# Attention over pairs of heads, with the later pairs' projections fed into its key loop and the normed tokens kept on chip

## Chip, cores and metric
One Trainium2 chip, the same program on its 8 cores. Core c computes 2048 of the 16384 output tokens; the two cores of a batch element share its 4096 tokens as keys and each computes them all. The metric is the device time of the slowest core, in microseconds.

## The reference, cut to what matters
```python
x = x + layernorm(attn(layernorm(x)))      # x: [4, 4096, 1024], 16 heads of 64
x = x + layernorm(ffn(layernorm(x)))
def attn(x):
    q, k, v = heads(x @ qkv_w.T + qkv_b)
    a = softmax(q @ k.T / 8)
    return merge(a @ v) @ proj_w.T + proj_b
```
The ffn (a router over 8 small experts, two integration steps, a refining MLP of 1024-2048-1024) is untouched by the change. Per core attention is 16 heads x 2048 queries x 4096 keys of 64 numbers; the projections are 4096 tokens for keys and values and 2048 for queries.

## The kernel before
It is four blocks written one behind the other, each with its own program for SP (DMA issue), GpSimd, VectorE, ScalarE and TensorE, with semaphores between them and a join at each block's end.

**Projections** (the functions with pre_). Eight chunks of 512 tokens. All of qkv_w is turned on TensorE into wT at the start. For each token tile of 128 rows VectorE takes the statistics (stats, L431), ScalarE normalizes (L524), TensorE turns it (L345) and VectorE copies it into XnT (L445), which holds two chunks: tiles of chunk c+1 are made among the units of chunk c. A unit is eight matmuls of 512 columns over all 128 rows (L394, L397) into one of four PSUM banks, so that evacuation and the next unit overlap. K goes to Kst (VectorE, L470), Q to Qst (ScalarE), V to Vst (VectorE, L477); squares (L532) summed by TensorE (L370) give the norms, from which a shift per query is made (C8), so that exp needs no running maximum. SP stores every chunk's K, Q and V to DRAM (s_kt, s_qt, s_v).

**Attention** (att_). SP loads one head's keys, queries and values per head, two buffers of each (load_head, L597 to L602). Keys carry a 65th row of ones and queries the shift, so scores are matmuls over 65 rows; values carry a 65th column of ones, which yields the softmax's sum. The work is 2048 units of 128 keys x 512 queries, three to a group: scores of three banks (L706), one exp over 128x1536 (ScalarE, L755), three value matmuls (L723) accumulated over 32 key tiles in banks 6 and 7. TensorE's order is values of group n, then scores of group n+4. Every 64 units VectorE copies 65x1024 out (L777), the sum's row goes by DMA to 128x8, is inverted (L779), goes to DRAM and back as a broadcast, and one multiply (L783) writes OT. GpSimd and SP cast and scale the FFN's weights meanwhile. At the end TensorE turns proj_w (L745) and ScalarE copies it (L759).

**Head and FFN** (from L786): output projection (L834, L836), both layer norms, the spill of the turned tokens, then the FFN (L1001 to L1153 on TensorE). The change leaves them as they are.

Of the kernel before, what the change touches and what calls it, by code (L numbers as in the profile page):

```python
# [14 lines left out]
QS = 1024  # L15
# [5 lines left out]
def build_nc():  # L21
# [32 lines left out]
    s_rc = spill("s_rc", [2, QS], F32)  # L54
# [46 lines left out]
    TOP = (nc.sbuf_usable_end - 4096) // 64 * 64  # L101
    C8 = at("C8", TOK, BF16, TOP)

    wT = nxt("wT", 8 * 3072, BF16)
    XnT = nxt("XnT", 2 * 8 * 512, BF16)
    Kst = nxt("Kst", 2 * 8 * 512, BF16)
    Qst = nxt("Qst", 8 * 512, BF16)
    Vst = nxt("Vst", 2 * 4 * 1040, BF16)
    xt = nxt("xt", 8 * 1024, F32)
    xn = nxt("xn", 2 * 1024, BF16)  # L110
    wst = nxt("wst", 4 * 1024, BF16)
    sqt = nxt("sqt", 4 * 512, BF16)
    vbc = nxt("vbc", 1024, F32)
    nq2 = nxt("nq2", TOK, F32)
    sel = nxt("sel", 8 * 128, BF16)
    qkvb_pp = nxt("qkvb_pp", 24, F32)
    bst = nxt("bst", 4 * 12, F32)
    mv = nxt("mv", 8, F32)
    rs = nxt("rs", 4, F32)
    nm = nxt("nm", 4, F32)  # L120
    km = nxt("km", 9, F32)
    swt_pp = nxt("swt_pp", 1, F32)
    pidx = nxt("pidx", 4, F32)
    rowb = nxt("rowb", 128, F32)
    identf = nxt("identf", 128, F32)
    assert place[0] <= TOP, place[0]
# [10 lines left out]
    projwT = nxt("projwT", 8 * 1024, BF16)  # L137
    projb_r = nxt("projb_r", 1024, BF16)
    pwst = nxt("pwst", 8 * 1024, BF16)
    ATT = place[0]  # L140
    KTa = [nxt("KTa%d" % i, S, BF16) for i in range(2)]
    QTa = [nxt("QTa%d" % i, TOK, BF16) for i in range(2)]
    Vb = [nxt("Vb%d" % i, 2080, BF16) for i in range(2)]
    Abuf = [nxt("Ab%d" % i, 1536, BF16) for i in range(4)]
    Osb = nxt("Osb", QS, F32)
    rb = at("rb", QS, F32, TOP)
    dn = nxt("dn", 8, F32)
    rc = nxt("rc", 8, F32)
# [81 lines left out]
    def sems(*names):  # L230
        for n in names:
# [26 lines left out]
    def tr_w(k):  # L260
# [9 lines left out]
    def tr_tok(c, i):  # L270
        return 8 + i if c == 0 else (tr_x1(i) if c == 1 else 32 + 4 * (c - 2) + i)

    def wrow(k):

        return (k + 8 if k < 8 else (k - 8 if k < 16 else k)) * 128

    def pre_gpsimd(g):
        g.iota(rowb, [[1, 128]], channel_multiplier=0, allow_small_or_imprecise_dtypes=True)
        g.iota(sselb.rearrange("p (a c) -> p a c", a=8), [[1, 8], [0, 64]],
               channel_multiplier=0, allow_small_or_imprecise_dtypes=True)  # L280
        g.iota(pidx[:, 0:1], [[0, 1]], channel_multiplier=1, allow_small_or_imprecise_dtypes=True)
        g.iota(rank8, [[-1, 8]], base=8, channel_multiplier=0, allow_small_or_imprecise_dtypes=True)
        g.drain().then_inc(sem["g_iota"], 1)
        for k in range(24):
            if k >= 4:
                g.wait_ge(sem["t_tr"], tr_w(k - 4) + 1)
            g.dma_start(out=wst[:, (k % 4) * 1024:(k % 4 + 1) * 1024], in_=qkv_w[wrow(k):wrow(k) + 128, :]) \
                .then_inc(sem["d_w%d" % (k % 4)], 16)
        for k in range(16):
            g.dma_start(out=s_fw1[k].rearrange("p (c n) -> p c n", c=8),  # L290
                        in_=fw1[:, k * 128:(k + 1) * 128].rearrange("(c p) n -> p c n", p=128)) \
                .then_inc(sem["d_spw"], 16)
# [1409 lines left out]
```

## Time and profile before
| | |
|---|---|
| runs | 2418.03 us median of 3 (2415.6 to 2424.15) |
| profiled execution | 2418.26 us, span of its slowest core 2416.7 |
| spans of the eight cores | 2400.3 to 2416.7 us |
| TensorE busy | 2120.6 us (88%) |
| ScalarE busy | 1637.3 us (68%) |
| VectorE busy | 1017.7 us (42%) |
| GpSimd busy | 277.1 us (11%) |
| moved | 256.4 MB, mean 106 GB/s |

Busy time is an average over stages with different limits, and matmuls are pipelined, with ends that are modelled: their true pace is read from the starts of many in a row. Idle time of an engine that is not the bottleneck costs nothing.

### The profile page before, as it was taken

Reading aid. Unit: us, or ns where it says so; the run is one execution under the profiler, and the core shown is the slowest. Engines: PE = TensorE matmul, PEld = TensorE weight load, DVE = VectorE, ACT = ScalarE, POOL = GpSimd, SP = SyncE. Lnnn points to the kernel's source line nnn. Section 1 sums busy time; section 2 is a strip of 40 time slices with the busy share of each in tenths; the row PEclk is TensorE's granted clock in tenths of the full one; section 3 lists DMA queues with packets and bytes.
Section 4 is the critical chain, followed back from the end, with each engine's and each line's share of the span. In section 5 each row is a group of like instructions: output and inputs, shape, how many; then the busy total and the mean of one; then the engine's idle time right before and its main releaser. Section 6 shows DMA issues by size and latency. Waiting matters only on the chain. (4 is left out here: it accounts for less than half of the span.)

```text
span 2416.7 us, 35587 instructions; the slowest of 8 cores (2400.3 to 2416.7 us)
## 1 busy us (share of the span) xinstructions
PE 2120.6 (88%) x11253; PEld 1053.9 (44%) x11344; DVE 1017.7 (42%) x1432; ACT 1637.3 (68%) x1832; POOL 277.1 (11%) x317
## 2 busy tenths in 40 slices
PE   4999996999999999999999865888979797989875
PEld 3444442444444444444444433463636363645533
DVE  6433652000001000001000566677595959596870
ACT  1344334999999999999999445656556556655542
POOL 1200000110011110000000230001121202021212
PEclk9999997999999999999999987989999999999988
DMA  8995754333332222222110471023545444363546
GB/s 183 136 161 100 131 73 101 72 75 84 84 78 62 62 62 45 49 45 45 32 32 10 138 244 58 18 80 111 170 140 166 140 131 160 113 200 105 184 157 209
DMA packets 192241, 256.42 MB, mean 106 GB/s; under 512 B 80112, under 2 KB 110832, under 8 KB 191040
## 3 DMA queue, kind: packets, MB, share of 16 engines
q1 hardware_dynamic: 143536, 216.67, 33.6%
q0 software_dynamic: 48528, 37.47, 9.7%
q8 instruction: 101, 1.65, 0.3%
q14 instruction: 76, 0.62, 0.1%
HBM read 228.18 MB, written 50.59 MB: 115 GB/s over the span
## 5 line engine op out<-in xcount | busy, mean ns | idle before, releaser
L755 ACT ACTIVATE Ab<-pf 128x1536 bf16<-128x1536 f32 (+1 forms) x683 | 922.8, 1525 | 21.2 <-PE pf L723 16.9
L706 PE MATMUL pf<-QTa,KTa 65*128 65x512 bf16 x2048 | 556.3, 380 | 29.7 <-DMA QTa<-C 17.6
L723 PE MATMUL pf<-Ab,Vb 128*65 128x512 bf16 x2048 | 554.6, 380 | 10.8 <-DVE Osb L777 10.8
L1257 ACT ACTIVATE T<-pf 128x512 f32<-128x512 f32 x480 | 261.5, 605 | 106.7 <-PE pf L1090 41.6
L723 PEld LDWEIGHTS pf<-Ab,Vb 128*65 128x65 bf16 x2048 | 226.1, 111 | 242.7 <-issue 23.8
L706 PEld LDWEIGHTS pf<-QTa,KTa 65*128 65x128 bf16 x2048 | 160.0, 96 | 336.4 <-issue 246.4
L777 DVE COPY Osb<-pf 65x1024 f32<-65x1024 f32 x32 | 39.1, 1221 | 601.3 <-PE pf L723 601.3
L1153 PE MATMUL pf<-ring,hrT 128*128 128x512 bf16 x510 | 137.8, 396 | 50.3 <-DMA ring<-s_fw 49.3
L394 PE MATMUL pf<-XnT,wT 128*128 128x512 bf16 x748 | 178.2, 382 | 3.3 <-DVE XnT L445 1.3
L1085 PE MATMUL pf<-CW,HL 128*128 128x512 bf16 x458 | 138.6, 412 | 19.5 <-ACT T L1257 17.5
L532 ACT ACTIVATE sqt<-Kst 128x512 bf16<-128x512 bf16 x64 | 40.3, 629 | 155.9 <-DVE Kst L470 144.3
L1090 PE MATMUL pf<-CW,HG 128*128 128x512 bf16 x466 | 134.6, 392 | 0.9
L1001 PE MATMUL pf<-intT,ring 128*128 128x256 bf16 x1024 | 116.2, 275 | 13.3 <-ACT intT L1227 8.4
L783 DVE TENSOR_TENSOR OT<-Osb,rb 64x1024 bf16<-64x1024 f32 x32 | 39.0, 1218 | 192.2 <-DMA rb<-s_rc 192.2
L397 PE MATMUL pf<-wT,XnT 128*128 128x512 bf16 x500 | 114.8, 379 | 1.7 <-DVE wT L445 1.3
L394 PEld LDWEIGHTS pf<-XnT,wT 128*128 128x128 bf16 x768 | 74.4, 98 | 87.8 <-issue 4.8
L1001 PEld LDWEIGHTS pf<-intT,ring 128*128 128x128 bf16 x1024 | 100.2, 99 | 27.6 <-issue 15.5
L1153 PEld LDWEIGHTS pf<-ring,hrT 128*128 128x128 bf16 x512 | 48.9, 99 | 121.6 <-issue 69.3
L1257 ACT ACT_TABLE_LOAD x64 | 82.1, 1283 | 14.9 <-PE pf L1082 14.0
L1597 POOL TENSOR_TENSOR FO<-FO,XB 128x1024 f32<-128x1024 f32 x16 | 70.7, 4420 | 154.1 <-ACT FO L1296 154.1
L1085 PEld LDWEIGHTS pf<-CW,HL 128*128 128x128 bf16 x480 | 48.5, 103 | 87.2 <-issue 42.8
L1210 ACT ACTIVATE hrT<-pf,fb_pp 128x256 bf16<-128x256 f32 x128 | 52.8, 471 | 48.3 <-PE pf L1001 48.2
(228 smaller groups left out, 2483.3 us busy)
## 6 DMA issues: line engine op xcount, KB each, us to landing
ring<-s_fw SPq DMA_DIRECT2D x384, 256.0 KB, 5.0
xt<-xb SPq DMA_DIRECT2D x32, 512.0 KB, 15.5
s_v<-Vst SPq DMA_DIRECT2D x8, 1040.0 KB, 15.7
Vb<-s_v SPq DMA_DIRECT2D x16, 520.0 KB, 7.6
s_kt<-Kst SPq DMA_DIRECT2D x8, 1024.0 KB, 9.4
KTa<-s_kt SPq DMA_DIRECT2D x16, 512.0 KB, 7.0
rb<-s_rc SPq DMA_DIRECT2D x32, 256.0 KB, 4.5
f2f<-fw SPq DMA_DIRECT2D x16, 512.0 KB, 6.6
```

Of the source, the lines that this page charges most:

```text
L394: mm = t.matmul(bank(u % 4), wTv[:, kc, e0:e0 + 128], XnTv[:, c & 1, kc, :], start=kc == 0, stop=kc == 7)
L397: mm = t.matmul(bank(u % 4), XnTv[:, c & 1, kc, (v // 2) * 128:(v // 2 + 1) * 128], wTv[:, kc, 2048 + (v % 2) * 512:2560 + (v % 2) * 512], ...
L706: mm = t.matmul(bank(u % 6), KTa[bi][0:65, kt * 128:(kt + 1) * 128], QTa[bi][0:65, q0:q0 + 512], start=True, stop=True)
L723: mm = t.matmul(bank(6 + hf)[0:65, :], Vbv[:, kt, :], Abuf[n % 4][:, u % 3 * 512:u % 3 * 512 + 512], start=kt == 0, stop=kt == 31)
L755: a.activation(out=Abuf[n % 4][:, 0:w], in_=bank(3 * (n % 2), 3)[:, 0:w], func=AF.Exp, scale=0.125) \
L1001: mm = t.matmul(ps, weights(kc), rhs[kc], start=kc == 0, stop=kc == last)
L1085: t.matmul(ps, HLv[it][:, c, tok], CWv[:, c, cols], start=c == 0, stop=False)
L1090: mm = t.matmul(ps, HGv[it][:, c, tok], CWv[:, c, cols], start=False, stop=c == 3)
L1153: mm = t.matmul(bank(4 + hf), hrTv[:, i, b * 128:(b + 1) * 128], ring[:, base + hf * 512:base + hf * 512 + 512], start=False, stop=i == 15)
L1210: a.activation(out=dst, in_=pf[0:parts, tile_at[n]:tile_at[n] + 256], func=AF.Gelu, bias=bias) \
L1257: a.activation(out=TS[slot][:, hf * 512:(hf + 1) * 512], in_=bank(n % 4), func=func) \
L1597: q.tensor_tensor(FO[B % 2], FO[B % 2], XB, ALU.add)
```

## The change
The projections and attention become one block.

The first part makes all normed, turned tokens and keeps them (XnT, 8x4096). Per chunk of 512 tokens TensorE turns four tiles, which ScalarE copies (turned), waits for all of them, and then computes only what the first pair of heads needs (K, Q) and values for the first two pairs. VectorE evacuates these units, takes the next chunk's statistics among them, and computes the centre (center) after the last.

Attention then runs over 8 pairs of heads, 128 steps p each: 4 query blocks of 512 x 32 key tiles. A step has two score matmuls of 64 rows (head A on partitions 0 to 63, head B on 64 to 127), one exp over 128x1024 whose bias is a shift per query block, and four value matmuls: the 128 keys are cut into row halves, and each half of each head is a matmul of 64 rows x 128 columns, of which 64 columns are ones. The halves are placed so that two matmuls in a row use different row halves and different banks; the second two wait for the first two (t_av1).

Between them up to four pieces of one unit of the next pair are fed (fed, spread). A K, Q or V unit has 16 pieces of two matmuls of 256 columns, a row half each; an N unit sums squares for the shift; W and P units turn a weight tile. All units share banks 6 and 7, so the first piece of each waits for VectorE's evacuation of the one before (v_e), and piece 8 for piece 7 (t_cr). At each end of 32 steps VectorE lifts 128x1024, at step 3 inverts two tiles of 64x512 (invert), at step 6 scales, at step 9 adds the bias of V and writes OT. The shift's root is a power on GpSimd. Keys, queries and values are no longer stored or loaded; the weights are loaded tile by tile through two buffers (wst), the casting of fw1 is spread over the pairs, fw2 is scaled in 34 halves, and the FFN's other weights are loaded after the last fed unit.

```diff
-    s_qt = spill("s_qt", [8, 128, TOK], BF16)
-    s_kt = spill("s_kt", [8, 128, S], BF16)
-    s_v = spill("s_v", [16, 128, 2080], BF16)
...
+    XnT = nxt("XnT", 8 * S, BF16)
+    wkq = nxt("wkq", 8 * 256, BF16)
+    wv = nxt("wv", 8 * 256, BF16)
+    Kp = [nxt("Kp%d" % i, S, BF16) for i in range(2)]
+    Qp = [nxt("Qp%d" % i, TOK, BF16) for i in range(2)]
+    Vp = nxt("Vp", 4 * 32 * 192, BF16)
+    Abuf = [nxt("Ab%d" % i, 1024, BF16) for i in range(4)]
...
+    for c in range(8):
+        if c == 0:
+            queue_unit("WK", 0, 0)
+            queue_unit("WV", 0, 0)
+            queue_unit("WV", 1, 0)
+            queue_unit("WQ", 0, 0)
+        queue_unit("K", 0, c)
+        queue_unit("V", 0, 2 * c)
+        queue_unit("NK", 0, c)
+        if c < 4:
+            queue_unit("Q", 0, c)
+        queue_unit("V", 0, 2 * c + 1)
+        if c < 4:
+            queue_unit("NQ", 0, c)
+        first_of.append(len(units))
+    for j in range(7):
+        jv = j // 2 * 2 + 2
+        queue_unit("WK", j + 1, 0)
+        queue_unit("WQ", j + 1, 0)
+        for i in range(13):
+            if i < 12:
+                queue_unit("K" if i < 8 else "Q", j + 1, i % 8)
+            if i in (1, 2) and j % 2 == 0 and jv < 8:
+                queue_unit("WV", jv + i - 1, 0)
+            if 3 <= i < 11 and jv < 8:
+                queue_unit("V", jv, j % 2 * 8 + i - 3)
+            if i >= 1:
+                queue_unit("NK" if i <= 8 else "NQ", j + 1, (i - 1) % 8)
+        first_of.append(len(units))
+    for k in range(8):
+        queue_unit("P", k, 0)
...
+    def spread(j):
+        at_step = 0
+        for n in range(first_of[8 + j], first_of[9 + j]):
+            for k in range(0, unit_pieces(n), 4):
+                fed[j, at_step] = (n, k, min(k + 4, unit_pieces(n)))
+                at_step += 1
+            if units[n][0] in ("NK", "NQ") and n + 1 < first_of[9 + j]:
+                at_step += 1
+        assert at_step <= 126, at_step
+
+    for j in range(7):
+        spread(j)
+    for k in range(8):
+        fed[7, 12 * k + 12] = (first_of[15] + k, 0, 1)
+
...
+        def piece(n, k):
+            kind, j, i = units[n]
+            if k == 0 and n >= 1:
+                t.wait_ge(sem["v_e"], n)
+            lo, hi = bank(6), bank(7)
...
+            elif kind in ("K", "Q"):
+                c0, kc = (0 if kind == "K" else 128), k % 8
+                if k == 8:
+                    t.wait_ge(sem["t_cr"], cross_no[n] + 1)
+                for r in range(2):
+                    s = (k // 8 + r) % 2
+                    mm = t.matmul((lo, hi)[s][:, 0:256], wkqv[64 * r:64 * r + 64, kc, c0:c0 + 128],
+                                  XnTv[64 * r:64 * r + 64, kc, i * 512 + s * 256:i * 512 + s * 256 + 256],
+                                  start=k == 0, stop=k == 15)
+                if k == 7:
+                    mm.then_inc(sem["t_cr"], 1)
...
+                m = square_no[kind[1], j, i]
+                t.wait_ge(sem["v_sq"], m + 1)
+                for r, ps in ((0, lo), (64, hi)):
+                    mm = t.matmul(ps, onesb[r:r + 64, :], sqt[m % 2][r:r + 64, :],
+                                  start=True, stop=True)
+                mm.then_inc(sem["t_u"], 1)
+
...
+        def scores(p):
+            j, qb, kt = p // 128, p // 32 % 4, p % 32
+            if p >= 2:
+                t.wait_ge(sem["a_exp"], p - 1)
+            if p % 128 == 0:
+                t.wait_ge(sem["v_e"], made(j))
+            for a in range(2):
+                mm = t.matmul(bank(2 * (p % 2) + a), Kp[j % 2][64 * a:64 * a + 64, kt * 128:(kt + 1) * 128],
+                              Qp[j % 2][64 * a:64 * a + 64, qb * 512:(qb + 1) * 512], start=True, stop=True)
+            mm.then_inc(sem["t_qk"], 1)
+
+        def values(p, turn):
+            j, kt = p // 128, p % 32
+            for r in range(2):
+                a = (p + turn + r) % 2
+                mm = t.matmul(bank(4 + a), Vpw[64 * r:64 * r + 64, j % 4, kt, 64 * a:64 * a + 128],
+                              Abuf[p % 4][64 * r:64 * r + 64, a * 512:(a + 1) * 512],
+                              start=kt == 0 and turn == 0, stop=kt == 31 and turn == 1)
+            return mm
+
+        def values_first(p):
+            t.wait_ge(sem["a_exp"], p + 1)
+            if p % 32 == 0 and p > 0:
+                t.wait_ge(sem["v_s"], p // 32)
+            values(p, 0).then_inc(sem["t_av1"], 1)
+
+        def values_second(p):
+            t.wait_ge(sem["t_av1"], p + 1)
+            values(p, 1).then_inc(sem["t_av"], 1)
+
...
+        scores(0)
+        scores(1)
+        for p in range(NP):
+            if p % 32 != 0:
+                values_first(p)
+            if p + 2 < NP:
+                scores(p + 2)
+            if (p // 128, p % 128) in fed:
+                n, k0, k1 = fed[p // 128, p % 128]
+                for k in range(k0, k1):
+                    piece(n, k)
+            if p % 32 == 0:
+                values_first(p)
+            values_second(p)
+
...
+        for rt in range(32):
+            if rt % 4 == 0:
+                rstd(rt // 4)
+            norm(rt)
+            if rt % 4 == 1:
+                turned(rt - 1)
+            if rt % 4 == 2:
+                turned(rt - 1)
+            if rt % 4 == 3:
+                turned(rt - 1)
+                turned(rt)
+        for p in range(NP):
+            if p % 128 == 0:
+                a.wait_ge(sem["g_ns"], p // 128 + 1)
+            a.wait_ge(sem["t_qk"], p + 1)
+            if p >= 4:
+                a.wait_ge(sem["t_av"], p - 3)
+            a.activation(out=Abuf[p % 4], in_=bank(2 * (p % 2), 2), func=AF.Exp, scale=0.125,
+                         bias=nshift[:, p // 32:p // 32 + 1]).then_inc(sem["a_exp"], 1)
...
+            elif kind in ("K", "Q"):
+                dst = (Kp if kind == "K" else Qp)[j % 2][:, i * 512:(i + 1) * 512]
+                bias = qkvb_pp[:, 8 + j:9 + j] if kind == "K" else qkvb_pp[:, j:j + 1]
+                v.tensor_scalar(dst.rearrange("p (b n) -> p b n", b=2), bank(6, 2).rearrange("p (b n) -> p b n", b=2)[:, :, 0:256], bias,
+                                None, ALU.add) \
+                    .then_inc(sem["v_e"], 1)
+                m = square_no[kind, j, i]
+                if m >= 2:
+                    v.wait_ge(sem["t_u"], square_sum[m - 2] + 1)
+                v.wait_ge(sem["v_e"], n + 1)
+                v.tensor_tensor(sqt[m % 2], dst, dst, ALU.mult).then_inc(sem["v_sq"], 1)
+            elif kind == "V":
+                slots = slice(j % 4, j % 4 + 2)
+                v.tensor_copy(Vpv[:, slots, 2 * i, 0:3:2, :], bank(6)[:, 0:256].rearrange("p (s a c) -> p s a c", s=2, a=2))
+                v.tensor_copy(Vpv[:, slots, 2 * i + 1, 0:3:2, :],
+                              bank(7)[:, 0:256].rearrange("p (s a c) -> p s a c", s=2, a=2)).then_inc(sem["v_e"], 1)
+            else:
+                dst = km[:, 2 * i:2 * i + 2] if kind == "NK" else qm[:, 2 * i:2 * i + 2]
+                v.tensor_reduce(dst, bank(6, 2).rearrange("p (b n) -> p b n", b=2), AX.X, ALU.max).then_inc(sem["v_e"], 1)
...
+        def lift(s):
+            v.wait_ge(sem["t_av"], 32 * (s + 1))
+            if s > 0:
+                v.wait_ge(sem["v_na"], 2 * s)
+            v.tensor_copy(Ssum, bank(4, 2)).then_inc(sem["v_s"], 1)
+
+        def invert(s):
+            v.wait_ge(sem["v_s"], s + 1)
+            v.reciprocal(Rec[0:64, :], Ssum[64:128, 0:512]).then_inc(sem["v_r"], 1)
+            v.reciprocal(Rec[64:128, :], Ssum[0:64, 512:1024]).then_inc(sem["v_r"], 1)
+
+        def scale(s):
+            v.wait_ge(sem["v_r"], 2 * s + 2)
+            v.tensor_tensor(Ssum[0:64, 0:512], Ssum[0:64, 0:512], Rec[0:64, :], ALU.mult).then_inc(sem["v_o"], 1)
+            v.tensor_tensor(Ssum[64:128, 512:1024], Ssum[64:128, 512:1024], Rec[64:128, :], ALU.mult) \
+                .then_inc(sem["v_o"], 1)
+
+        def place_out(s):
+            j, cols = s // 4, slice(s % 4 * 512, s % 4 * 512 + 512)
+            v.wait_ge(sem["v_o"], 2 * s + 2)
+            v.tensor_scalar(OTv[0:64, j, cols], Ssum[0:64, 0:512], qkvb_pp[0:64, 16 + j:17 + j], None, ALU.add) \
+                .then_inc(sem["v_na"], 1)
+            v.tensor_scalar(OTv[64:128, j, cols], Ssum[64:128, 512:1024], qkvb_pp[64:128, 16 + j:17 + j], None,
+                            ALU.add).then_inc(sem["v_na"], 1)
 
...
+            lo, hi = max(first_of[c], 4), first_of[c + 1]
+            for i in range(4):
+                for n in range(lo + (hi - lo) * i // 4, lo + (hi - lo) * (i + 1) // 4):
+                    unit(n)
+                if c < 7:
                     stats(4 * (c + 1) + i)
...
+            if c < 7:
+                center(c + 1)
+        for p in range(NP):
+            if (p // 128, p % 128) in fed:
+                n, k0, k1 = fed[p // 128, p % 128]
+                if k1 == unit_pieces(n):
+                    unit(n)
+            if p >= 32 and p % 32 == 3:
+                invert(p // 32 - 1)
+            if p >= 32 and p % 32 == 6:
+                scale(p // 32 - 1)
+            if p >= 32 and p % 32 == 9:
+                place_out(p // 32 - 1)
+            if p % 32 == 31:
+                lift(p // 32)
+        invert(31)
+        scale(31)
+        place_out(31)
+        v.wait_ge(sem["a_sw"], 1)
+        v.tensor_scalar(swpp[:, 1:2], swpp[:, 0:1], -1.0, 1.0, ALU.mult, ALU.add)
```

## Rows read from the trace of the kernel before

**Rows 1.** Spans and granted clock of the cores.
```profile
core 0: 2416.7 us, clock 0.955
```

**Rows 2.** Windows by stage: length, busy time of each engine, PEclk, DMA share, GB/s.
```profile
0.00:392.00 392.00, 330.37 (x1790) 164.07 (x1824) 194.14 (x331) 129.28 (x184) 30.55 (x50) 0.98 0.79 129
392.00:1350.00 958.00, 928.91 (x4160) 389.84 (x4160) 87.19 (x97) 931.52 (x692) 70.17 (x59) 0.99 0.27 56
1350.00:2416.70 1066.70, 861.32 (x5303) 500.00 (x5360) 736.33 (x1005) 576.51 (x956) 176.43 (x208) 0.91 0.45 143
```

**Rows 3.** Groups of attention, 1000 to 1200 us: busy us, mean ns | idle before.
```profile
L755 ACT ACTIVATE Ab<-pf 128x1536 bf16<-128x1536 f32 x146 | 197.5, 1528 | 3.6 <-PE pf L723 3.5
L706 PE MATMUL pf<-QTa,KTa 65*128 65x512 bf16 x438 | 118.0, 377 | 2.5 <-ACT Ab L755 2.2
...
L783 DVE TENSOR_TENSOR OT<-Osb,rb 64x1024 bf16<-64x1024 f32 x7 | 8.5, 1218 | 41.5 <-DMA rb<-s_rc 41.5
```

**Rows 4.** Timeline of attention's start and a half head's end; two 512-wide ScalarE copies later.
```profile
392.12 2.72 PE L706 MATMUL pf<-QTa,KTa 65*128 65x512 bf16 x6 [17.62 <-DMA QTa<-C]
...
813.42 1.22 DVE L777 COPY Osb<-pf 65x1024 f32<-65x1024 f32 x1 [18.26 <-PE pf L723]
...
815.27 17.58 ACT L755 ACTIVATE Ab<-pf 128x1536 bf16<-128x1536 f32 x13 [0.71 <-PE pf L723]
...
1465.45 1.08 ACT L1227 ACTIVATE MK<-pf 128x512 bf16<-128x512 f32 x2 [0.35 <-PE pf L1054]
```

**Rows 5.** Timeline of TensorE late in the projections: start, length, count.
```profile
363.98 10.52 PE L397 MATMUL pf<-wT,XnT 128*128 128x512 bf16 x48
```

**Rows 6.** Windows where the clock or the DMA rate matters, columns as in rows 2.
```profile
400.00:404.00 4.00, 4.00 (x11) 1.58 (x10) 0.00 (x0) 2.31 (x2) 0.00 (x0) 0.50 0.77 228
408.00:412.00 4.00, 4.00 (x20) 1.87 (x19) 0.00 (x0) 3.85 (x4) 0.00 (x0) 1.00 0.00 0
1345.00:1350.00 5.00, 0.00 (x0) 0.00 (x0) 1.22 (x1) 2.76 (x4) 0.00 (x0) 0.61 0.18 52
1350.00:1354.00 4.00, 3.35 (x11) 1.45 (x13) 0.00 (x0) 0.00 (x0) 0.00 (x0) 0.63 0.38 114
1500.00:1520.00 20.00, 11.82 (x95) 9.78 (x96) 11.42 (x31) 4.51 (x8) 0.00 (x0) 0.67 0.00 1
1780.00:1800.00 20.00, 14.76 (x64) 6.03 (x64) 19.79 (x16) 13.49 (x21) 8.96 (x3) 1.00 0.36 112
```

**Rows 7.** Groups of VectorE: the first 392 us, attention, and the FFN.
```profile
L470 DVE TENSOR_SCALAR Kst<-pf,qkvb_pp 128x512 bf16<-128x512 f32 x64 | 46.8, 740 | 27.7 <-PE pf L394 26.1 <-remote 1.2
...
L431 DVE BATCH_NORM_STATS2 bst<-xt 128x6 f32<-128x512 f32 x64 | 40.8, 679 | 0.2 <-issue 0.2
...
L412 DVE MEMSET Vst<- 128x8320 bf16 x1 | 7.0, 6992 | 1.7 <-issue 1.7
...
L491 DVE TENSOR_REDUCE km<-pf 16x1 f32<-16x512 f32 x8 | 5.4, 669 | 0.0
...
L779 DVE RECIPROCAL rc<-dn 128x8 f32<-128x8 f32 x7 | 1.4, 203 | 16.7 <-DMA dn<-Osb 16.7
...
L1415 DVE COPY hl<-pf 128x2 f32<-128x2 f32 x16 | 2.5, 159 | 0.5
```

**Rows 8.** Timeline of the start, and of attention's end.
```profile
19.86 0.21 DVE L436 BATCH_NORM_AGGREGATE mv<-bst 128x2 f32<-128x12 f32 x1
20.18 1.28 ACT L513 ACT_TABLE_LOAD   x1 [20.18 <-DVE mv L436]
...
22.92 2.37 ACT L524 ACTIVATE xn<-xt,nm,rs 128x1024 bf16<-128x1024 f32 x2 [0.87 <-DVE nm L441]
...
1339.62 2.48 PE L745 MATMUL pf<-identb,pwst 128*128 128x128 bf16 x40
...
1340.32 7.44 ACT L759 ACTIVATE projwT<-pf 128x1024 bf16<-128x1024 bf16 x8 [1.40 <-PE pf L745]
...
1350.23 0.10 PEld L834 LDWEIGHTS pf<-projb_r,row 128*128 128x128 bf16 x1 [5.56 <-issue]
```

More of the change, by code:

```diff
@@ L100, in build_nc @@
     place[0] = PHASE_A
[L101 to L114, printed above, removed]
@@ L139, in build_nc @@
[L139 to L148, printed above, removed]
-    iwbc = nxt("iwbc", 1024, F32)
-    f2f = nxt("f2f", 1024, F32)
-    f2b = nxt("f2b", 1024, BF16)
@@ L270, in tr_tok @@
[L270 to L292, printed above, removed]
-        g.wait_ge(sem["d_spw"], 16 * 16)
@@ L295, in pre_sync, with queue_unit @@
-    def pre_sync(e):
-        for rt in range(4):
+    NP = 1024
+    units, first_of, weight_order = [], [0], []
+    def queue_unit(kind, j, i):
+        if kind in ("WK", "WQ", "WV", "P"):
+            weight_order.append(len(units))
+        units.append((kind, j, i))
+    for c in range(8):
[13 more added lines that the diff above has]
+        first_of.append(len(units))
@@ new lines, in build_nc, with unit_pieces @@
+    for k in range(8):
+        queue_unit("P", k, 0)
+    unit_no = {u: n for n, u in enumerate(units)}
+    square_no = {u: n for n, u in enumerate(u for u in units if u[0] in ("K", "Q"))}
+    square_sum = [unit_no["N" + u[0], u[1], u[2]] for u in units if u[0] in ("K", "Q")]
+    cross_no = {unit_no[u]: m for m, u in enumerate(u for u in units if u[0] in ("K", "Q", "V"))}
+    def unit_pieces(n):
+        return 16 if units[n][0] in ("K", "Q", "V") else 1
+    fed = {}
+    def spread(j):
[7 more added lines that the diff above has]
+        assert at_step <= 126, at_step
@@ new lines, in build_nc, with made, normed, weight_rows @@
+    for j in range(7):
+        spread(j)
+    for k in range(8):
+        fed[7, 12 * k + 12] = (first_of[15] + k, 0, 1)
+    def made(j):
+        return first_of[8 + j]
+    def normed(j):
+        return unit_no["NQ", j, 3] if j > 0 else unit_no["NK", 0, 7]
+    def weight_rows(n):
+        kind, j, i = units[n]
+        if kind == "P":
+            return proj_w[j * 128:(j + 1) * 128, :]
+        r = {"WQ": 0, "WK": 1024, "WV": 2048}[kind] + j * 128
+        return qkv_w[r:r + 128, :]
+    def att_sync(e):
+        for rt in range(8):
@@ L306, in pre_sync @@
+        for rt in range(8, 32):
+            e.wait_ge(sem["a_xn"], rt - 7)
+            e.dma_start(out=xt[:, (rt % 8) * 1024:(rt % 8 + 1) * 1024], in_=xb[rt * 128:(rt + 1) * 128, :]) \
+                .then_inc(sem["d_xt%d" % (rt % 8)], 16)
         e.dma_start(out=rb1_pp, in_=rb1.rearrange("(c p) -> p c", p=128),
@@ L408, in pre_vector @@
-    def pre_vector(v):
+        e.dma_start(out=iwbc, in_=iw.unsqueeze(0).broadcast_to([128, D]),
+                    allow_slow_non_contiguous=True).then_inc(sem["d_iw"], 16)
+        for m in range(34):
+            cols = slice(m % 2 * 512, m % 2 * 512 + 512)
+            if m > 0:
+                e.wait_ge(sem["g_f2"], m)
+            if m < 2:
+                e.dma_start(out=f2f, in_=fb2[cols].unsqueeze(0).broadcast_to([128, 512]),
+                            allow_slow_non_contiguous=True).then_inc(sem["d_f2l"], 16)
+            else:
+                e.dma_start(out=f2f, in_=fw2[(m - 2) // 2 * 128:(m - 2) // 2 * 128 + 128, cols]) \
+                    .then_inc(sem["d_f2l"], 16)
+            if m >= 3:
+                n = m - 3
+                e.dma_start(out=s_fw2[n // 2, :, n % 2 * 512:n % 2 * 512 + 512], in_=f2b).then_inc(sem["d_f2s"], 16)
@@ L425, in pre_vector @@
         v.drain().then_inc(sem["v_ident"], 1)
+        for s in range(4):
+            v.memset(Vpv[:, s, :, 1, :], 1.0)
         def stats(rt):
```

683 lines of the change are left out of this document (235 added, 448 removed).

## Prediction
> **What bounds the kernel now.** I read the spans and clocks of all cores first: core 0 is the slowest, with a mean clock of 0.955 [rows 1]. Then the busy time by stage [rows 2]: projections up to 392 us (TensorE 330 of 392 busy), attention from 392 to 1350 (958 us, ScalarE 932 busy, TensorE 929), and the output projection with the FFN, 1066.7 us, which the change does not touch. In the groups of attention [rows 3] the exp of 128x1536 is what everything waits for; ScalarE's idle before it is 3.6 us in 200. The timeline round a half head's end [rows 4] gives the pace, 13 exps in 17.58 us, 1.35 each, and one 0.71 us hole while VectorE copies 65x1024 out (1.22 us). So the projections are TensorE's time, attention is ScalarE's, with TensorE just behind: 48 matmuls of 512 columns take 10.52 us, 0.216 each [rows 5], and 2048+2048 of them are 885 us of the 958.
>
> **What goes.** All of the K/Q/V work of later heads leaves the first stage, and with it the stores, reloads and the 17.6 us hole at its end [rows 4]. Two x 1.22 us of VectorE per half head and the three small DMAs of the softmax sum go too. The reloads and the weight casts on SP and POOL were beside attention's work and cost nothing either way; in the new order the x loads are 2 MB per chunk of about 30 us, under 70 GB/s where attention's start shows 228 [rows 6], hidden.
>
> **New first stage.** Per chunk of 512 tokens the code is now serial: VectorE's last statistics come after the chunk's last unit, ScalarE normalizes only then, and TensorE's units wait for all four turned tiles. Statistics 2x0.68+0.21 = 1.5 us [rows 7, 8]; rstd and centre 1.6 (19.86+0.21 to 22.92 without the 1.28 table load) [rows 8]; four norms at 1.19 (2.37 for two) and four copies at 0.93 (7.44 for eight) 8.5, with the last transposes 8.9 [rows 8]: 12 us in which TensorE only transposes. Then the units, each of which waits for the evacuation of the one before (one PSUM pair). A K, Q or V unit is 16 pairs of 256-column matmuls. Its weight loads bound a pair at 2x0.062 (40 transposes, each with its load, in 2.48 us [rows 8]), its columns at 0.108: 1.7 to 2.0 us, plus 0.3 for the wait in its middle, plus 1.1 for the drain (a matmul lasts 0.38 at a pace of 0.216, so 0.17 [rows 3, 5]), the semaphore and the 0.74 us evacuation [rows 7]: 3.4. An N unit is 0.2+0.3+1.2 (reduce of 1024 by twice 0.669 less its fixed part)=1.8. Four chunks with queries: 4x3.4+2x1.8+12 = 29; three without: 3x3.4+1.8+12 = 24; the last 12; the start 34 (memsets of Vp 6.9 by the 0.84 ns an element of the old Vst memset, four statistics, four weight tiles in turn, then tokens) [rows 7, 8]: 235 us. But 12 us with transposes alone look like the stretch after 1340 us, where the clock was at 0.61, and the old attention started at the lower level (1.2 GHz) and stayed there to 407 us though TensorE was mostly busy [rows 6]. At that level a unit is 1.5 us longer, the stage 279. I take 270, near the low level. Saved against 392: 122 us.
>
> **New attention, ScalarE.** 1024 exps of 128x1024. Between 0.54 (two of 512 in 1.08) and 1.35 (1536) a line gives 0.95, and the 1024-wide copies ran at 0.93 [rows 4, 8]. I take 0.94: 963 us, above the 947 of before, because the fixed part is paid 1024 times and not 683.
>
> **New attention, TensorE.** Whether two 64-row matmuls in the two row halves run together is not in this trace: every matmul here uses 65 rows or more. Bounds: one after the other, or as one. I take as one, since each half writes another bank and has its own weights; that it is between is inside the range. The Trainium skill, TensorEngine Tiling (Array Packing), section Tiling Modes, says that tiles load weights and multiply in parallel; no row here shows it, and by it the sum is the one below, by the other bound that of the rival without it. Taken as one, a light step costs 3x0.216 = 0.65 us of TensorE, and ScalarE's 0.94 counts. A step with four pieces costs 0.65+4x(0.108 to 0.124) = 1.08 to 1.14, say 1.12, and TensorE counts. Heavy steps: 84 K/Q and 48 V units x4 = 528. Light: 496. 528x1.12+496x0.94 = 1057. Weight transposes (8x0.062 more in 28 steps) 6. Each K/Q/V unit's evacuation takes 1.1 us from its last piece, and the next unit's first piece comes 3x0.216 later: 0.45 us short, in full before 48 V units, mostly absorbed by the light step before the other 84 (0.1): 30. Lift of 128x1024 at each of 32 boundaries: 1.56 us with its latencies, less the scores and pieces placed before it, 0.8 [rows 4]: 26.
>
> **The reciprocals.** They were 128x8; now they are two of 64x512 in every 32 steps, and VectorE is in order. 203 ns for 8 elements against 159 for a copy of 2 [rows 7] is 44 ns over about 7 elements, 6.3 ns each where a plain operation costs 1.0 (669 for 512). So 512 take 0.67 us if the surplus is fixed, 3.3 if it is per element. I take 3.3: a plain operation's fixed part is in the 159 already, and nothing else in so small a tile asks for 44 ns. Two are 6.6 us. While they run no unit is evacuated. TensorE has the next unit as cover: 4x1.12 plus the usual 1.1. From 6.6+0.8 that leaves 1.9 (after a V unit, when the next is a one-step N, 5; after N 1.3); scale and place_out, four operations of 64x512 in the same queue at 0.4 to 0.7 (1.22 for 1024 [rows 3]), add 0.7. 2.6 us at 26 boundaries with fed units = 68. Nothing gives it back: ScalarE looks two steps ahead, and the light steps are already its own pace. The clock at the start of attention and after such holes: 20, from the 2.5 us at 0.63 after the hole of 1345 to 1350 [rows 6] and bounds 0 to 80.
>
> **Sum.** 270 + (1057+6+30+26+68+20 = 1207) + last division 6.6+2.9 = 9.5 (before: 1339.6 to 1350.2 [rows 8]) + 1066.5 = 2553, and 1.6 between span and time of the profiled execution (2418.26 us, the median is 2418.03): 2555 us, +5.7%. What moved under attention, 132 units, was worth 122 us outside it and costs some 250 inside, since ScalarE left TensorE only 0.29 us free in a step.
>
> **Rivals.**
> TensorE and VectorE keep up (the other side): fed steps at ScalarE's pace or at 1.075, reciprocals at 0.67. Then 270 + (963 to 1034) + 26+6 + 4 + 1066.5+1.6 = 2337 to 2408, centre 2370. For it: VectorE was busy for 87 of attention's 958 us [rows 2] and the mean load of TensorE per pair of heads, 120 us, is just ScalarE's 120. Against: the order is fixed in both queues. It decides when attention's excess over 963+26 is below about 82 us; I count 218.
> No concurrency: heavy 6x0.216+8x0.108 = 2.16, light 1.30, 1785 us, with boundaries and evacuations 1871: 275+1871+9+1068 = 3223. Against it: nothing in the trace.
> Reciprocals dearer still, eight times a copy's 1.0 ns an element: 4.2 us, two 8.4, so 1.8 to 2 us more at 26 places and 2 at the end: 2607. In the Trainium skill, VectorE: DVE Perf Modes, section Walkthrough: the 8-slice pipeline in each mode, the reciprocal is an iterative divide with a repeat count of 8; the 203 ns row bears 6.3 of those 8 out.
> The clock falls inside attention: TensorE is 0.65 of 0.94 busy in light steps. 1500 to 1520 us shows 0.67 at 12 of 20 us busy, but 1780 to 1800 shows 1.00 at 15 of 20 [rows 6]. At the low level a light step is 3x0.427 = 1.28; a third to all of the 496 gives 56 to 169: about 2660.
> A mixture (cheap reciprocals, but evacuations late and the low clock at first): 2430 to 2490.
>
> **Chances.** Forecast 0.40 (own range 2500 to 2620), keeps up 0.18, mixture 0.10, eight passes 0.13, clock 0.12, no concurrency 0.07. The range 2380 to 2740 leaves out the lower half of the second and the last. A measurement of this kernel tells about 0.3%. Faster 0.20 (the second case and a little of the mixture), within 0.3% 0.04, slower 0.76.
>
> **What would show it.** Attention begins at 270 and not 235; exps of 0.94 in light steps; steps of 1.08 to 1.14 where pieces are fed; pairs of matmuls starting within some ns; RECIPROCAL of 64x512 at 3.3 us, and a TensorE hole of 2 to 5 us waiting for VectorE after each; the FFN stage at 1066 us. A reciprocal near 0.7, or a first stage under 230, would bring it to even; serial matmuls would make it far worse.

## The result, and the profile after

The changed kernel takes 2708.18 us (median of 4 runs, 2705.81 to 2807.91), against 2417.93 for the kernel before in the same session: ratio 1.1193 [1.1166, 1.122]. It is slower by 290 us where 137 were forecast. Some executions of this program, before and after the change, are disturbed on one die of the chip; ratios here use the others, and an effect in microseconds is a difference of such ratios times 2418.

First the cores of the kernel after, as in [rows 1].
```profile
core 5: 2704.2 us, clock 0.910
```
Its windows by stage (columns as in [rows 2]: busy us of PE, PEld, DVE, ACT, POOL with counts, PEclk, DMA share, GB/s). They are cut at the first score matmul and at the first matmul of the head.
```profile
0.00:287.00 287.00, 135.82 (x1209) 91.98 (x1210) 98.19 (x192) 73.42 (x81) 5.77 (x16) 0.69 0.27 67
287.00:1641.90 1354.90, 1115.46 (x10761) 627.36 (x10762) 587.78 (x622) 1089.92 (x1026) 108.87 (x126) 0.95 0.16 25
1641.90:2704.20 1062.30, 863.27 (x5360) 499.81 (x5360) 736.76 (x1005) 576.91 (x956) 177.46 (x208) 0.91 0.44 143
```
The first stage fell from 392 to 287 us, attention with its last division rose from 958 to 1355, and the rest is as it was [rows 2]. The clock of the first stage is 0.69 where it was 0.98.

The groups of attention (busy us, mean ns | idle before; the rows of before are [rows 3] and [rows 7]):
```profile
L607 ACT ACTIVATE Ab<-pf,nshift 128x1024 bf16<-128x1024 f32 x1024 | 1088.4, 1114 | 268.9 <-PE pf L513 263.8 <-PE pf L521 3.2 <-issue 1.2
...
L693 DVE RECIPROCAL Rec<-Ssum 64x512 f32<-64x512 f32 x32 | 107.1, 3346 | 1.2
...
L675 DVE TENSOR_REDUCE km<-pf 128x2 f32<-128x1024 f32 x56 | 68.6, 1225 | 30.9 <-PE pf L502 30.6
L660 DVE TENSOR_SCALAR Kp<-pf,qkvb_pp 128x512 bf16<-128x512 f32 x56 | 42.1, 751 | 187.7 <-PE pf L478 187.5
```
ScalarE was busy almost without a gap before (3.6 us idle in 200); now the exps (L607) wait 269 us in all, nearly always for the scores (L513). The waits of the same stretch (total us, times, longest) say what TensorE waited for in turn:
```profile
ACT Ab L607 <- PE pf L513: 263.8, 218, 15.6
...
PE pf L478 <- DVE km L675: 40.1, 10, 6.1
PE pf L502 <- DVE Vp L671: 33.4, 48, 3.7
...
PE pf L521 <- DVE Ssum L689: 26.2, 31, 1.3
PE pf L502 <- DVE Qp L660: 22.6, 10, 4.6
...
PE pf L491 <- DVE Qp L660: 18.9, 18, 4.5
PE pf L478 <- DVE Kp L660: 18.1, 7, 3.0
```
All are evacuations by VectorE (the norm's reduce km, values Vp, queries Qp, keys Kp) or the lift of the sums (Ssum). The waits of up to 6.1 us are those behind the reciprocals, as the timeline round one end of 32 steps shows:
```profile
634.78 1.23 DVE L689 COPY Ssum<-pf 128x1024 f32<-128x1024 f32 x1 [20.01 <-PE pf L521]
...
636.15 1.15 PE L521 MATMUL pf<-Ab,Vp 64*128 64x512 bf16 x6 [0.51 <-DVE Ssum L689]
...
637.12 0.39 PE L513 MATMUL pf<-Qp,Kp 64*128 64x512 bf16 x2
...
637.67 1.11 ACT L607 ACTIVATE Ab<-pf,nshift 128x1024 bf16<-128x1024 f32 x1 [1.10 <-PE pf L513]
...
638.79 3.34 DVE L693 RECIPROCAL Rec<-Ssum 64x512 f32<-64x512 f32 x1
...
640.97 0.40 PE L513 MATMUL pf<-Qp,Kp 64*128 64x512 bf16 x2
...
642.05 0.40 PE L513 MATMUL pf<-Qp,Kp 64*128 64x512 bf16 x2
642.15 3.35 DVE L694 RECIPROCAL Rec<-Ssum 64x512 f32<-64x512 f32 x1
642.26 0.62 PE L478 MATMUL pf<-XnT,wkq 64*128 64x256 bf16 x8
642.70 0.61 PE L521 MATMUL pf<-Ab,Vp 64*128 64x512 bf16 x4
...
645.53 0.75 DVE L660 TENSOR_SCALAR Kp<-pf,qkvb_pp 128x512 bf16<-128x512 f32 x1
...
646.43 0.61 PE L478 MATMUL pf<-XnT,wkq 64*128 64x256 bf16 x8 [2.90 <-DVE Kp L660]
...
647.84 4.37 ACT L607 ACTIVATE Ab<-pf,nshift 128x1024 bf16<-128x1024 f32 x4 [3.04 <-PE pf L513]
```
A K unit's last piece is in at 642.9; its evacuation stands behind two reciprocals of 3.35 us and comes at 645.53; TensorE's next piece waits 2.90 us and ScalarE 3.04. Four value matmuls (L521) last 0.61 together where one lasts 0.39, so two at a time run side by side; scores come every 1.08 us where four pieces are fed (640.97 to 642.05). One behind the other the four would last 0.39 + 3 x 0.216 = 1.04.

Behind such a hole TensorE is often slower as well. At the next pair of reciprocals (from 682.54) a V unit's evacuation comes late, TensorE waits 3.67 us, and then works at the lower of its two clock levels, 1.2 GHz: four value matmuls last 1.09 us instead of 0.61, and the window a little later (columns as above) has a granted clock of 0.50.
```profile
690.69 1.09 PE L521 MATMUL pf<-Ab,Vp 64*128 64x512 bf16 x4
```
```profile
693.00:696.00 3.00, 3.00 (x24) 1.76 (x20) 1.53 (x3) 1.82 (x3) 0.00 (x0) 0.50 0.00 0
```
The granted clock falls so within 4 to 10 us of the start of 21 of the 26 pairs of reciprocals that stand among fed units.

A light stretch is this, eight exps from start to end in 8.18 us: (8.18-1.11)/7 = 1.01 each, against the 0.94 forecast.
```profile
1442.64 8.18 ACT L607 ACTIVATE Ab<-pf,nshift 128x1024 bf16<-128x1024 f32 x8 [0.17 <-PE pf L521]
```
And one chunk of the first stage, from the last statistics to the first two units:
```profile
107.54 0.21 DVE L639 BATCH_NORM_AGGREGATE mv<-bst 128x2 f32<-128x12 f32 x1
...
109.33 2.38 ACT L579 ACTIVATE xn<-xt,nm,rs 128x1024 bf16<-128x1024 f32 x2 [0.52 <-DVE nm L644]
...
117.49 1.02 ACT L585 ACTIVATE XnT<-pf 128x1024 bf16<-128x1024 bf16 x1 [0.44 <-PE pf L456]
118.85 3.93 PE L478 MATMUL pf<-XnT,wkq 64*128 64x256 bf16 x32 [1.45 <-ACT XnT L585]
...
123.79 2.25 PE L491 MATMUL pf<-wv,XnT 64*128 64x256 bf16 x32 [1.01 <-DVE Kp L660]
```
11 us pass without a unit, and the K unit behind them takes 3.93 us, the V unit after it 2.25, with the same 32 matmuls. The granted clock is 0.51 from 118.8 to 122.8 us and 1.00 from 123.8 to 126.0.

### The profile page after: what moved, and what is told of

It reads as the page before. It is cut to its first block and busy times, and to the rows that moved or that the text cites. A ratio compares the mean times of both kernels' runs of the same rounds, so it can differ in the third digit from the quotient of the medians.

```text
span 2704.2 us, 50746 instructions; the slowest of 8 cores (2691.9 to 2704.2 us)
## 1 busy us (share of the span) xinstructions
PE 2114.6 (78%) x17328; PEld 1219.2 (45%) x17328; DVE 1422.7 (53%) x1819; ACT 1740.3 (64%) x2063; POOL 292.1 (11%) x350
## 5 line engine op out<-in xcount | busy, mean ns | idle before, releaser
L607 ACT ACTIVATE Ab<-pf,nshift 128x1024 bf16<-128x1024 f32 x1024 | 1088.4, 1114 | 268.9 <-PE pf L513 263.8
L521 PE MATMUL pf<-Ab,Vp 64*128 64x512 bf16 x4096 | 701.8, 388 | 57.9 <-DVE Ssum L689 26.2
L513 PE MATMUL pf<-Qp,Kp 64*128 64x512 bf16 x2048 | 415.3, 387 | 3.0 <-ACT Ab L607 1.1
L521 PEld LDWEIGHTS pf<-Ab,Vp 64*128 64x128 bf16 x4096 | 248.9, 95 | 294.9 <-issue 271.7
L478 PE MATMUL pf<-XnT,wkq 64*128 64x256 bf16 x3072 | 260.9, 294 | 82.1 <-DVE km L675 46.0
L478 PEld LDWEIGHTS pf<-XnT,wkq 64*128 64x128 bf16 x3072 | 177.2, 102 | 187.2 <-issue 136.8
L491 PE MATMUL pf<-wv,XnT 64*128 64x256 bf16 x2048 | 172.7, 297 | 53.0 <-DVE Qp L660 22.9
L491 PEld LDWEIGHTS pf<-wv,XnT 64*128 64x128 bf16 x2048 | 118.0, 102 | 123.8 <-issue 92.8
L513 PEld LDWEIGHTS pf<-Qp,Kp 64*128 64x128 bf16 x2048 | 124.3, 95 | 60.7 <-issue 20.5
L693 DVE RECIPROCAL Rec<-Ssum 64x512 f32<-64x512 f32 x32 | 107.1, 3346 | 1.2
L694 DVE RECIPROCAL Rec<-Ssum 64x512 f32<-64x512 f32 x32 | 107.1, 3346 | 1.0
```

Of the source, the lines that this page charges most:

```text
L478: mm = t.matmul((lo, hi)[s][:, 0:256], wkqv[64 * r:64 * r + 64, kc, c0:c0 + 128], XnTv[64 * r:64 * r + 64, kc, i * 512 + s * 256:i * 512 + ...
L491: mm = t.matmul((lo, hi)[s][:, 0:256], XnTv[64 * r:64 * r + 64, kc, i * 256 + s * 128:i * 256 + s * 128 + 128], wvv[64 * r:64 * r + 64, kc ...
L513: mm = t.matmul(bank(2 * (p % 2) + a), Kp[j % 2][64 * a:64 * a + 64, kt * 128:(kt + 1) * 128], Qp[j % 2][64 * a:64 * a + 64, qb * 512:(qb ...
L521: mm = t.matmul(bank(4 + a), Vpw[64 * r:64 * r + 64, j % 4, kt, 64 * a:64 * a + 128], Abuf[p % 4][64 * r:64 * r + 64, a * 512:(a + 1) * 51 ...
L607: a.activation(out=Abuf[p % 4], in_=bank(2 * (p % 2), 2), func=AF.Exp, scale=0.125, bias=nshift[:, p // 32:p // 32 + 1]).then_inc(sem["a_e ...
L693: v.reciprocal(Rec[0:64, :], Ssum[64:128, 0:512]).then_inc(sem["v_r"], 1)
```

## The experiments

Seven change one thing each and three combine them. All but the third start from the kernel after.

**Reciprocals in eight parts.** The same elements in parts of 64x128, so that VectorE is held 0.95 us at a time.
```diff
-            if p >= 32 and p % 32 == 3:
-                invert(p // 32 - 1)
+            if p >= 32 and 3 <= p % 32 < 19 and p % 2 == 1:
+                invert(p // 32 - 1, (p % 32 - 3) // 2)
```
The division's scale and place_out move to steps 21 and 25.

> The two reciprocals of 64x512 become eight of 64x128, one at every second step from 3 to 17, scale at 21 and place_out at 25. Theory A (VectorE's 6.7 us in one piece holds up the evacuations): VectorE's total stays 213 us, but no evacuation waits over 1 us, so attention loses most of 138 us of stalls: about 2590 us. Theory B (it is the sum of VectorE's work, or TensorE's own pace, and the place does not matter): 2690 to 2708.

Measured: ratio 1.0759 [1.0669, 1.0849], 105 us less than after. The exps' idle time for the scores fell from 263.8 to 149.1 us, and from 300 to 1500 us no wait was over 2.7. The timeline has the parts between the evacuations:
```profile
640.12 0.75 DVE L660 TENSOR_SCALAR Kp<-pf,qkvb_pp 128x512 bf16<-128x512 f32 x1 [2.06 <-PE pf L478]
...
641.43 0.95 DVE L695 RECIPROCAL Rec<-Ssum 64x128 f32<-64x128 f32 x1
...
644.99 0.42 DVE L670 CAST Vp<-pf 128x256 bf16<-128x256 f32 x1 [2.61 <-PE pf L491]
```

**No reciprocals.** Multiplications by zero of the same shape take their place, so the division is left out.
```diff
-            v.reciprocal(Rec[0:64, :], Ssum[64:128, 0:512])
+            v.tensor_scalar(Rec[0:64, :], Ssum[64:128, 0:512], 0.0, None, ALU.mult)
```


> The reciprocals are replaced by a multiplication of the same tiles by zero: the division by the softmax's sum is left out, and attention's output is the bias alone. Theory A: the whole price of the reciprocals, stalls and the 6.7 us at the end, 138 + 6 less a rest of 15: about 2580 us. Theory B (the boundary's stalls come from the lift and the handshake of units): above 2660.

Measured: ratio 1.0638 [1.0593, 1.0684], 134 us less. From the first exp to the last it is 1211.6 us against 1340.7: inside attention the reciprocals' length costs 129 us. Splitting them gives 116 us of it back (1224.5) without leaving them out. The clock is part of the price. Attention's window here:
```profile
284.50:1497.00 1212.50, 1078.64 (x10754) 613.82 (x10752) 393.77 (x614) 1085.63 (x1024) 109.57 (x126) 0.99 0.19 28
```
The granted clock is 0.99 where it was 0.95, and TensorE is busy 1079 us where it was 1115. By the starts of the exps in the kernel after, 38 steps behind the holes were partly at the lower level and took 20 us more in all than such steps take at the higher: an estimate of the clock's part of the 129.

**The exp's bias operand, in the kernel before.** A column of zeros is handed to exp as its bias; nothing else changes.
```diff
-                         func=AF.Exp, scale=0.125)
+                         func=AF.Exp, scale=0.125, bias=zb)
```


> The kernel before with a bias per partition (a column of zeros) in its exp, nothing else. If the 1.01 us of the 128x1024 exp, where 0.94 was expected, comes from the bias operand, every one of the 683 exps is 0.05 to 0.08 us longer: 2455 to 2470 us. If it comes from the width (a fixed part per instruction larger than the line through 512 and 1536 says), nothing changes: 2418 us.

Measured: ratio 1.0235 [1.02, 1.027], 57 us more, 0.083 us for each of 683 exps. The group from 1000 to 1200 us, to be read against L755 of [rows 3]:
```profile
L757 ACT ACTIVATE Ab<-pf,zb 128x1536 bf16<-128x1536 f32 x139 | 199.8, 1604 | 2.6 <-PE pf L724 2.6
```
1604 ns against 1528: 76 ns for the operand alone. If it costs the same at 1024 columns, 0.94 + 0.07 is the 1.01 of the new kernel's light step. The Trainium skill, ScalarE: Activation LUTs, section What ACT_TABLE_LOAD costs, puts a pointer operand of 128x1 at about 93 ns; the 76 here is a little less. By that figure a light step would be 0.94 + 0.09 = 1.03, an estimate.

**Blank steps behind V units.** A V unit, and a K or Q unit that stands before one, is followed by a step in which nothing is fed.
```diff
+            if units[n][0] == "V" or (units[n][0] in ("K", "Q") and units[n + 1][0] == "V"):
+                at_step += 1
```


> A step without pieces is left after every V unit and after every K or Q unit that a V unit follows (16 more in pairs 0 to 5), the work is the same. If the 0.5 us at the first step of a V or N unit is the wait for VectorE's evacuation of the one pair of banks, 96 of them go: 2655 to 2665 us, also because a late evacuation after the reciprocals has a step more. If the 0.5 us is the step's own work, the time is unchanged at 2708.

Measured: ratio 1.0976 [1.091, 1.1042], 52 us less. The ratio is the slowest core's, and that one had a low granted clock in this run: 0.879 on core 3 of the profiled execution against 0.917 on core 0.
```profile
core 0: 2613.7 us, clock 0.917
...
core 3: 2666.3 us, clock 0.879
```
On core 0 attention is 1258.3 us from its first exp to its last, 82 less than the 1340.7 of after, and that is the better figure for the edit. The step of a V unit's first pieces went from 1.62 to 1.01 us, that of an N unit with a blank step ahead of it from 1.51 to 1.01, and the 29 N units that still stand right behind another unit stay at 1.51. That is 48 x 0.61 + 48 x 0.50 = 53 us for the handshake between units; the other 29 come from units that now end elsewhere against the reciprocals.

**TensorE kept busy in the first stage.**
```diff
             for rt in range(4 * c, 4 * c + 4):
+                for k in range(24 if rt % 4 == 0 and c > 0 else 5):
+                    t.matmul(bank(2), onesb, sselb, start=True, stop=True)
                 token_tile(rt)
```


> Before the token tiles of each chunk TensorE now runs dummy matmuls of 128 rows by 512 columns into a free bank (24 ahead of the first tile of chunks 1 to 7, 5 ahead of each other tile); nothing is left out. Theory A: the first stage of 287 us is 40 to 50 us too long since TensorE idles over the norms and then works its 30 to 40 units at the low level (a K unit 3.93 us against 2.25). Then the granted clock from 80 to 280 rises from 0.54 to 0.63 to above 0.8, attention starts at 240 to 255, and the time is 2665 to 2680. Theory B: the stage is held by the wait for statistics and norms and by VectorE, whatever the clock: attention starts at 280 to 290 and the time stays at 2700 to 2715, or is a little longer from the dummies.

Measured: ratio 1.1119 [1.1088, 1.1149], 18 us less. The stage of this kernel:
```profile
0.00:264.00 264.00, 165.01 (x1488) 99.87 (x1505) 98.19 (x192) 72.86 (x81) 5.78 (x16) 0.92 0.29 73
```
The clock rose from 0.69 to 0.92 and the first exp came at 264.6 instead of 287.7: the higher clock is worth 23 us here, net of the dummies' own time, half of what was expected. What still lies between 264 and the 235 forecast for the full clock is not taken apart; the dummies may be part of it.

**Norms and units overlapped.** Statistics of the next chunk right behind this chunk's first two units, its four token tiles between the later ones.
```diff
-            for rt in range(4 * c, 4 * c + 4):
-                token_tile(rt)
...
+                if c < 7:
+                    for i in after.get(n - lo, ()):
+                        token_tile(4 * c + 4 + i)
```


> First stage alone: VectorE takes the statistics of the next chunk within the first two units of this one, and TensorE turns the next chunk's four token tiles between this chunk's later units, so that units and norms overlap. Theory A: the stage pays norms and units one after the other (some 12 us without units for each of 8 chunks), so attention starts at 210 to 240 instead of 287, and the time is 2630 to 2660. Theory B: VectorE or the DMA of the tokens sets the stage: attention starts at 275 or later, and the time is 2695 or more.

Measured: ratio 1.1035 [1.1013, 1.1056], 38 us less; first exp at 245.2. Between the theories' numbers, nearer to the first: overlapping the norms is worth 42 us, not 47 to 77, and a little of that may be the clock, 0.76 where it was 0.69.
```profile
0.00:245.00 245.00, 118.77 (x1212) 81.92 (x1212) 97.64 (x192) 74.07 (x81) 5.78 (x16) 0.76 0.31 79
```

**Scores ahead of the lift.** Those of step p+3 are issued before the lift is waited for, and not again at p+1.
```diff
             if p % 32 == 0:
+                if p > 0:
+                    scores(p + 3)
                 values_first(p)
```


> At each of 31 boundaries the scores of the third step ahead are issued before TensorE waits for the lift of the sums, so the exp after the lift has its scores. Theory A: the lift's 1.65 us a boundary (forecast 0.8) is the lift, 1.2 us, in series with a score matmul and its exp; issued ahead, it falls to about 0.7: 2708 less 25 to 35, so 2675 to 2685. Theory B: the lift only uncovers a debt that the kept order of TensorE holds anyway (the values of the step, the fed pieces), and the time moves by less than 8 us.

Measured: ratio 1.1147 [1.1118, 1.1176], 11 us less. Both theories miss. The exp behind the lift now comes in time, and the next one is late instead: 31 gaps of 1.4 us one step further on, where there were 32 of 1.7. TensorE's own wait for the lift fell from 26.2 to 11.3 us, the exps' wait for scores only from 263.8 to 256.9.

**Four together:** eight parts, blank steps, overlap, scores ahead.

> Four edits together: the reciprocals in eight parts, scores issued ahead of the lift, blank steps behind V units, and the overlapped first stage. If the terms add, alone 101 + 30 + 45 + 60 us, it comes to 2470 to 2500; if the blank steps and the split reciprocals cure the same stall (a unit's evacuation behind a reciprocal), 2500 to 2540. Under 2418, the kernel before, it comes only if the exp's step falls below 1.01 us, which none of the four touches: 32 blocks of at least 33 us are 1056 us, where the kernel before needs 1073 for attention and its heads' units together, 25 us saved there would have to outweigh what is fed.

Measured: ratio 1.0266 [1.0241, 1.0291], 224 us less than after, 64 more than before; alone the four gave 105+52+38+11 = 206. Read from the profiles' exps instead, where the blank steps count on core 0, they gave 116+82+42+8 = 248 alone and 182+43 = 225 together. So they add but for some 20 us, as blank steps and split reciprocals in part cure the same stall. The waits and one lift of it, in a stretch with nothing fed:
```profile
ACT Ab L616 <- PE pf L515: 93.6, 107, 16.5
```
```profile
1303.73 1.23 DVE L698 COPY Ssum<-pf 128x1024 f32<-128x1024 f32 x1 [5.47 <-PE pf L523]
1304.64 0.39 PE L515 MATMUL pf<-Qp,Kp 64*128 64x512 bf16 x2 [0.62 <-ACT Ab L616]
...
1305.10 1.91 PE L523 MATMUL pf<-Ab,Vp 64*128 64x512 bf16 x10
1306.83 0.39 PE L515 MATMUL pf<-Qp,Kp 64*128 64x512 bf16 x2
...
1307.38 1.11 ACT L616 ACTIVATE Ab<-pf,nshift 128x1024 bf16<-128x1024 f32 x1 [0.87 <-PE pf L515]
```
TensorE owes the values of two and a half steps when the lift is done (x10 at 1305.10), and the next scores stand behind them.

**The debt spread over 28 steps,** with the scores three steps ahead and each step's values behind them; otherwise as the four.
```diff
+            lag = p >= 32 and 1 <= p % 32 <= 28
+            if lag and p + 3 < NP:
+                scores(p + 3)
             if p % 32 != 0:
                 values_first(p)
```


> As the four edits together, but from each lift on scores are issued three steps ahead and the values of a step after them, for the 28 steps that follow, so that TensorE works off what it owes after the lift a little in each step. Theory A: the stall only moved from the exp after next to the one after that (30 stalls of 0.9 to 1.4 us, 39 us in all) because the values of three steps stand in front of the next scores; spread out, they vanish: 2484 less 25 to 40, so 2445 to 2460. Theory B: the lift is in series with the exps through the four exp tiles, whatever the order of TensorE: within 8 us of 2484.

Measured: ratio 1.0264 [1.0238, 1.0289], the same as without. One gap stays at each boundary, most of them 0.6 to 1.2 us, but it has gone to the other side of the lift: it now stands ahead of the first exp of the new block.
```profile
1300.44 1.91 PE L523 MATMUL pf<-Ab,Vp 64*128 64x512 bf16 x10
...
1302.17 0.39 PE L515 MATMUL pf<-Qp,Kp 64*128 64x512 bf16 x2
...
1302.72 4.13 ACT L619 ACTIVATE Ab<-pf,nshift 128x1024 bf16<-128x1024 f32 x4 [0.79 <-PE pf L515]
...
1303.82 1.23 DVE L701 COPY Ssum<-pf 128x1024 f32<-128x1024 f32 x1 [4.87 <-PE pf L523]
```
Four exps run through this lift (1303.82) without a gap, so theory B, the lift in series with the exps, is refuted here. Theory A misses too, and the edit shows why: its order keeps the values one step late through all 28 steps, and where it ends, ten value matmuls (x10 at 1300.44) stand in a row ahead of the next scores. What TensorE owes was moved once more, and not worked off in small parts as the edit meant; whether that would help stays open.

**The same with a busier first stage.**

> The same with 5 dummy matmuls before each token tile and 3 behind each unit of the first stage. Theory A: clock of the first stage 0.7 to 0.8 goes to above 0.9, attention starts at 225 to 238 instead of 245, and the time is 8 to 18 us under the kernel without them. Theory B: with the overlap nothing is left that the clock sets: within 5 us. In either case still above 2418 unless the lifts cost nothing: exps of 1.01 us make 1036 us of attention, the first stage 230, the ends and the feed-forward part 1075, and fed steps 45 more: 2386 with every stall gone.

Measured: ratio 1.0281 [1.0245, 1.0316], no difference from the one above. The stage up to the first exp:
```profile
0.00:252.40 252.40, 161.09 (x1492) 94.49 (x1492) 97.14 (x192) 74.04 (x82) 5.78 (x16) 0.93 0.30 77
```
The clock rose from 0.77 to 0.93, and the first exp came 7 us later (252.4 against 245.3). The dummies are 280 matmuls more in TensorE's queue, so the run shows that they do not pay here; what the clock alone would give is not shown. No version beat the kernel before.

## Why the forecast was right in sign and wrong in size

The terms, forecast against measured, on the profiled execution:

| term | forecast | measured |
|---|---|---|
| first stage | 270 | 287 |
| 496 light steps | 0.94: 466 | 1.01: 501 |
| 528 heavy steps | 1.12: 591 | 1.08: 570 |
| evacuations before the next unit | 30 | 64 |
| lifts | 26 | 53 |
| reciprocals, and the clock behind them | 68 + 20 | 129 |
| weight transposes | 6 | about 27, the remainder |
| last division | 9.5 | 11.2 |
| head and FFN | 1066.5 | 1062.3 |

Measured, attention from its first score to its last lift is 1630.7-287.0 = 1343.7; evacuations are 0.54 x 48 (a V unit's first step 1.62 against 1.08) and 0.50 x 77 (an N unit's step 1.51 against 1.01, where it stands right behind another unit); lifts are 32 gaps of 1.65 us. Of the remainder some 10 us are steps with weight transposes outside the lifts (1.3 to 2.0 us each, against 1.01); the rest stays open. The reciprocals' 129 is what leaving them out gave back, and it holds the clock's part, some 20. The forecast had 20 for the clock in a term of its own, at attention's start and after holes, and that was right in kind and size; the stalls alone are then some 109 against 68.

**The reciprocals** are the step that failed by most. Their length was right, 3346 ns against 3.3 us. The stall was worked out for an average place, 2.6 us each with the next unit as cover; measured it is 129/26 = 5.0 for each of 26 ends with fed units, about 0.8 of it the clock, and the ends differ: up to 8 us at each. The order written out in the kernel decides where a unit ends: where an N, V or short unit's evacuation comes just behind the start of invert, the cover is one step and not four (waits of 6.1 us for km), and the table of units could have been walked through for each of the 26.

**Light steps.** A line through copies and exps without a bias operand gave 0.94, and the change adds that operand. The diff shows it and the sum did not charge it; shown in the kernel before, at 1536 columns, it costs 76 ns a time. The forecast also gave this term no bounds.

**Evacuations.** "Mostly absorbed by the light step before the other 84" failed. An N unit's step waits for the evacuation and the squares of the unit before, and ScalarE at 1.01 us a step has nothing with which to catch up: each 0.5 us stays. The blank steps show it: with one ahead, an N unit's step is a light step, 1.01.

**Lifts.** Sized at 0.8 us, measured 1.65: the scores placed before the lift cover one exp, but six value matmuls (x6 at 636.15) then stand ahead of the next scores. Both experiments on it moved these owed values, ten in a row by then, and neither worked them off: the gap went one step further, then ahead of the lift. What would remove it is not shown.

**First stage.** 17 us over. It starts later (the first unit stands at 49 us; 34 were forecast for the start). Low clock and serial norms are both shown as causes of its length, 23 and 42 us. They are not shown to add: once the norms overlapped, the dummies that lifted the clock made the stage 7 us longer.

**Right:** pairs of 64-row matmuls in the two row halves run together, heavy steps at 1.08, the clock's price inside attention (0.95 as the mean of the stage, low mainly behind the reciprocals' holes), the feed-forward stage, and that ScalarE leaves TensorE too little room for what is fed. Of the rivals, serial matmuls, reciprocals of 4.2 us and a clock that falls in the light steps (they stay at 1.01) are refuted. "Keeps up" is refuted too: even with every reciprocal gone the ratio is 1.0638.

What is left of the four-edit kernel's 64 us is not taken apart by a run. An estimate from rows: without the bias operand only the light steps would be shorter, since heavy steps go at TensorE's 1.08, so 496 x 0.07 = 35 us at most. The kernel would still be slower than before. That was not tried, since the shift per query block is what keeps exp in range.

## What to carry to other kernels

Where one engine runs without a gap and its work is cut into steps, a stall on any feeder was not made up here: walk the in-order queues through every boundary, and do not price a long instruction by its average place. Break long operations of the engine that frees the buffers (reciprocals above all) into parts shorter than the slack of its customers. An edit that reorders the queue can move what an engine owes without paying it: look where the gap went. Charge every operand that a change adds to the instruction that sets the pace, here 76 ns in each step that goes at that instruction's pace.

## What the runs showed of the hardware

RECIPROCAL costs 0.95 us for 128 elements and 3.346 for 512 per partition: 6.2 ns an element over some 0.15 us fixed. Two 64-row matmuls on different row halves and banks run as one, 0.61 us for four of 512 columns where one lasts 0.39. A column bias adds 76 ns to an exp of 128x1536. Behind 21 of 26 pairs of reciprocals the granted clock fell to the lower level, and four value matmuls took 1.09 us instead of 0.61; without the reciprocals attention's mean clock was 0.99 and not 0.95. The granted clock of a stage rose from 0.69 to 0.92 when dummy matmuls filled its pauses, and a unit of 32 matmuls takes 3.93 us at the stage's low level behind a pause (granted clock 0.51) and 2.25 after it (1.00).
